# Turned probabilities copied ahead of the cross weights, first heads selected ahead of the second low part, in a fused decoder layer

**Profile.** How to read it: one execution, slowest core, us unless ns; L and a number is a source line. 1 busy time by engine, 2 the same in 40 slices (tenths; PEclk the granted TensorE clock), 3 DMA queues, 4 the chain that set the end, 5 groups by cost and what they waited for, 6 DMA issues and landing times.

```text
span 84.7 us, 1606 instructions; the slowest of 8 cores (83.8 to 84.7 us)
## 1 busy us (share of the span) xinstructions
PE 72.4 (85%) x604; PEld 55.9 (66%) x604; DVE 40.2 (47%) x131; ACT 35.0 (41%) x94; POOL 36.6 (43%) x43
## 2 busy tenths in 40 slices
PE   5949999999999976869999999999989887996510
PEld 4729999977878845757876688646745763863210
DVE  0027444659989579480303251030335478575340
ACT  6043443259823799942285127516510202311020
POOL 5800003298503019920995999999970000000000
PEclk9999999999999999999999999999999999999985
DMA  0988999999999999984000000000000000000001
GB/s 7 280 167 266 297 273 311 310 353 327 332 334 304 352 318 323 305 295 196 25 8 0 0 0 0 0 0 8 0 0 0 0 0 0 0 8 0 0 0 62
DMA packets 4279, 11.57 MB, mean 137 GB/s; under 512 B 432, under 2 KB 816, under 8 KB 3760
## 3 DMA queue, kind: packets, MB, share of 16 engines
q1 hardware_dynamic: 4272, 11.47, 43.2%
HBM read 11.34 MB, written 0.13 MB: 135 GB/s over the span
## 4 chain that ended last, share of the span: by engine, by line
PE 55%; DVE 21%; ACT 8%; issue 8%; DMA 5%; DVEq 0%; ACTq 0%
PE bank L317 14%; PE bank L355 9%; DMA first_sb<-first 5%; PE bank L364 4%; DVE neg_max_sb L668 3%; DVE junk_dve_sb L739 3%; PE bank L477 3%; PE bank L296 2%; PE bank L502 2%; PE bank L459 2%; PE bank L437 2%; PE bank L332 2%; PE bank L279 2%; PE bank L258 2%; DVE v_sb L693 1%
## 5 line engine op out<-in xcount | busy, mean ns | idle before, releaser
L234 PE MATMUL bank<-zeros_sb 128*128 128x256 bf16 x93 | 13.4, 301 | 0.9 <-DVE zeros_sb L714 0.9
L317 PE MATMUL bank<-fn_hl_sb,xwk_hl_sb 128*128 128x512 f32 x48 | 13.1, 408 | 1.1 <-issue 1.1
L234 PEld LDWEIGHTS bank<-zeros_sb 128*128 128x128 bf16 x93 | 9.8, 112 | 3.2 <-DVE zeros_sb L714 0.9
L317 PEld LDWEIGHTS bank<-fn_hl_sb,xwk_hl_sb 128*128 128x128 f32 x48 | 8.4, 188 | 3.2 <-issue 1.7
L355 PE MATMUL bank<-x_hl_sb,wk_hl_sb 128*128 128x256 f32 x48 | 7.9, 339 | 1.2 <-ACT x_hl_sb L539 1.2
L355 PEld LDWEIGHTS bank<-x_hl_sb,wk_hl_sb 128*128 128x128 f32 x48 | 7.7, 249 | 1.7 <-ACT x_hl_sb L539 1.7
L549 ACT ACTIVATE probs_sb<-bank,neg_max_sb 128x128 f32<-128x128 f32 (+1 forms) x16 | 6.6, 438 | 2.8 <-DVE neg_max_sb L668 2.8
L862 POOL TENSOR_TENSOR wv_hl_sb<-wv_sb,wv_hl_sb 128x512 fp32r<-128x512 f32 x4 | 5.6, 1406 | 3.2 <-ACT wv_hl_sb L539 3.2
L862 POOL TENSOR_TENSOR xwk_hl_sb<-xwk_sb,xwk_hl_sb 128x512 fp32r<-128x512 f32 x4 | 5.0, 1291 | 4.1 <-ACT xwk_hl_sb L539 4.1
L894 POOL TENSOR_TENSOR first_sb<-first_sb,rows_sb 128x512 f32<-128x512 f32 x4 | 5.0, 1288 | 3.9 <-DMA first_sb<-w_gate_up 3.9
L900 POOL TENSOR_SCALAR fn_sb<-fn_sb,ctx_rms_sb 128x512 f32<-128x512 f32 x4 | 6.3, 1566 | 0.0
(11 more groups left out here) (163 smaller groups left out, 132.7 us busy)
## 6 DMA issues: line engine op xcount, KB each, us to landing
rows_sb<-rows SPq DMA_DIRECT2D x1, 1216.0 KB, 18.9
first_sb<-first SPq DMA_DIRECT2D x3, 384.0 KB, 5.1
wq_sb<-wq SPq DMA_DIRECT2D x4, 256.0 KB, 9.3
wv_sb<-wv SPq DMA_DIRECT2D x4, 256.0 KB, 9.7
fn_sb<-ctx_rows SPq DMA_DIRECT2D x4, 256.0 KB, 10.7
xwk_sb<-xwk SPq DMA_DIRECT2D x1, 1024.0 KB, 13.4
wo_sb<-wo SPq DMA_DIRECT2D x1, 1024.0 KB, 16.0
xwq_sb<-xwq SPq DMA_DIRECT2D x1, 1024.0 KB, 21.5
```

The costliest lines, as they stand in the source:

```text
L234: pe.matmul(dst[:, 0:2 * P], zeros[:].to_broadcast([P, P]), zeros[:].to_broadcast([P, 2 * P]), start=True, stop=True)
L317: ins = pe.matmul(x_bank[f % 2][:], w_hl["xwk"][:, s, k, f * P:(f + 1) * P], fn_hl[:, m, k], start=(i == 0), stop=(i == len(steps) - 1))
```

**Timings so far.**

- Time, median of 2 runs: 89.91 us (87.42 to 92.41)
- Profiled execution's own time: 86.91 us
- Its span, slowest core: 84.7 us (83.8 to 84.7 over the 8 cores)
- Busy: PE, PEld, DVE, ACT, POOL: 72.4, 55.9, 40.2, 35.0, 36.6 us
- Granted TensorE clock, all cores: 0.980 to 0.995
- The same, core 0, 24 to 43 us and 64 to 80 us: 1.00
- The same, core 0, 80 to 84 us (PE busy 0.38 us of 4): 0.73
- Chain that ended last: PE 55%, DVE 21%, ACT 8%, issue 8%, DMA 5%

**Computes.**

```python
x = layernorm(x + attn(x))       # causal self attention, 32 heads of 16
x = layernorm(x + xattn(x, ctx)) # one head of 512, rmsnorm on context, Q and K
x = layernorm(x + ffn(x))        # quantised gate/up (256), silu, quantised down

# xattn
features_n = rmsnorm(features, fn_w)
Q = rmsnorm(text @ Wq.T + bq, qn_w)
K = rmsnorm(features_n @ Wk.T + bk, kn_w)
attended = softmax(Q @ K.T / sqrt(512)) @ features_n
```

**Patch.** On ScalarE the turned copies 2 and 3 go ahead of all four cross weights, and weights 2 and 3 go behind the last exponentials and context parts. On VectorE the selection of the first heads and two score maxima go ahead of the second context low part. On TensorE the sixth group of transposes goes ahead of the first cross keys, which then run as 12 matmuls in one piece. No instruction is added or removed.

```diff
@@ TensorE
             turn_probs(4)
-            cross_keys(0, 0, 6)
             turn_probs(5)
-            cross_keys(0, 6, 12)
+            cross_keys(0, 0, 12)
             mix(2)
@@ ScalarE
             exps(5)
+            turn(2)
+            turn(3)
             context_high(1)
             act.wait_ge(loaded["xwk"], 16)
             high("xwk", 0)
             high("xwk", 1)
-            turn(2)
-            turn(3)
+            exps(6)
+            context_high(2)
+            context_high(3)
+            exps(7)
             high("xwk", 2)
             high("xwk", 3)
-            exps(6)
-            exps(7)
-            context_high(2)
-            context_high(3)
             turn(4)
@@ VectorE
             context_low(0)
-            context_low(1)
             select_heads(0)
             score_max(6)
             score_max(7)
+            context_low(1)
             shares_of(2)
             select_heads(1)
```

**Forecast.** A chain shared by ScalarE, VectorE and TensorE bounds 28 to 36.8 us, then TensorE; -0.04 - 0.33 + 0.2 gives about -0.1 to -0.2 us on a span of 84.7, so 87.0 us, range 86.1 to 88.5.

**Effect.** Change in run time: +1.4%.

The changed kernel takes 88.26 us (median of 11 runs, 87.9 to 88.87), the kernel before 87.03 us on the same chip (10 runs). The ratio is 1.0137, with a 95% interval of 1.0099 to 1.0176: the change costs about 1.2 us. The forecast was 87.0 us, slightly faster. The chip has a slower state in some executions, so ratios and counts of core spans go by the fast ones alone, while medians are over all runs.

A forecast was written before the change was run, and what follows sets the result against it.

The forecast's parts named there:

- the gap before the second mix: TensorE's 1.30 us idle until the first heads are selected; second mix to begin near 31.25 instead of 32.49, about 1.2 us earlier.
- ScalarE's list of work: ScalarE without idle time from 28.8 to about 36.4 us; the same work precedes the cross keys, last weight ready near 36.7.
- start of the cross keys: First cross matmuls on TensorE to start near 36.75 us, as before at 36.79; term of -0.04 us.
- idle about 2 us in one piece: TensorE before the cross keys: about 2 us idle in one piece, given as what could make the granted clock fall.
- the strongest way to slower: Granted clock falls after TensorE's idle; twelve cross matmuls at half clock add 3.1 us, 90.1 us; slower by over 2%: 0.11.
- stall on GpSimd: GpSimd's last low half ready at 38.7 to 38.9 us, eighth cross matmul wants it at 38.6: stall of 0.1 to 0.3.
- sixth transposes out of the string: Sixth transpose, which split the cross keys at 38.26 us, now runs in TensorE's gap before them; gain of 0.33 us.

**Why the prediction was wrong.**

**The main cause.** The change costs 1.2 us because TensorE's idle time came together into one stretch of 1.97 us before the cross keys, and after it the granted clock fell from 1.00 to 0.50 on some of the cores, for most of the twelve cross matmuls (on core 0 from about 37.3 to 40.7 us). They took 4.52 us on such a core and 3.45 us on one whose clock held, 1.07 us more. That this is the cause was shown by filling the stretch with 12 dummy matmuls and touching nothing else: the time went from 88.26 to 87.05 us (from 1.0137 to 0.9997 of the kernel before), with all cores at 1.00 through the cross keys. Splitting the string of matmuls instead left it at 88.54 us, 1.0127 of the kernel before.

**What was right.** The prediction said that the gap before the second mix would close, that ScalarE's list of work would pin the start of the cross keys where it was, that TensorE would idle about 2 us in one piece there (1.97 measured), and that GpSimd's late low halves would stall the eighth cross matmul. Each is in the trace, the stall on the cores whose clock held. It also named the fall of the clock after that stretch as the strongest way to slower.

**The step that failed.** The sum that gave 87.0 us has no term for the clock, whose fall was worth 1.07 us. The prediction named its fall, but left it out of the sum without giving a reason, and gave all outcomes slower by over 2% a chance of 0.11. Two idle stretches of 1.30 and 1.11 us and one of about 2 us thus counted the same. They aren't: with two stretches all eight cores stayed at 1.00 through the cross keys in the profile, with one it fell on three. Over 19 executions before and 9 after, core spans of 85.05 us or more went from 8 of 152 to 36 of 72. As the slowest of eight cores is what counts, and each execution had three to five such cores, every execution paid. That 88.26 us still lies inside the stated 86.1 to 88.5 us is owed to the width of the range: the sum points the other way, and the fall as it was priced would have led out of the range.

**The size of that step.** The prediction priced the fall at 3.1 us, all twelve matmuls at double their time, and so at 90.1 us. Against a core whose clock held it cost 1.07 us. The price of one matmul was nearly right: 0.43 us from start to start at 0.50, against 0.24 us at 1.00 (2.93 us for twelve in one piece without a stall, in the kernel with weights 2 and 3 moved back), 1.8 times. Two other things made it smaller. The clock was down for only 3.4 us of the 4.52, so seven matmuls ran wholly at 0.50 and two in part: the string lengthened by 1.59 us (4.52 against 2.93), not by 3.1. And 0.52 us of that lay already in the 3.45 us of a core whose clock held, through its stall on GpSimd; the slowed core 0 shows no such stall, as it reached the eighth matmul later. With 1.1 us in place of 3.1, the slow outcome would have lain within 2%, near 88.1 us.

**The small terms.** Core 1 before the change:

```profile
29.55 0.66 PE L246 MATMUL bank<-k_t_sb,q_heads_sb 64*128 64x256 f32 x4
...
35.86 1.63 PE L317 MATMUL bank<-fn_hl_sb,xwk_hl_sb 128*128 128x512 f32 x6 [1.10 <-issue]
...
39.15 0.34 PE L269 MATMUL bank<-shares_sb,consts_sb 128*64 128x64 f32 x4
```

On this core, whose clock held, the stretch from the last score matmuls of the fourth chunk to the third mix went from 9.60 to 9.83 us (39.64 - 29.81 after it), +0.23, where the sum said -0.1 to -0.2. Its parts:

| | predicted | measured, core 1 |
|---|---|---|
| start of the cross keys | -0.04 | +0.07 |
| sixth transposes out of the string | -0.33 | -0.36 |
| stall on GpSimd | +0.1 to +0.3 | +0.52 |

The string with the transposes in it took 3.29 us (39.15 - 35.86), without them and without a stall 2.93 us (with weights 2 and 3 moved back), so the transposes were priced well. The stall is the term that was too small: it shows as 0.20 us of idle time, but the string lengthened by 0.52 us (3.45 against 2.93). Why by so much more than the idle time stays open. With the clock held by filling, this +0.23 is not resolved in the times (87.05 against 87.19 us).

**Where the gain went.** The earlier selection and turned copies did gain 1.37 us at the second mix on core 1 (forecast: about 1.2), and the rest of the change gave it back by putting weights 2 and 3 last on ScalarE. With those two conversions alone moved back, the idle stretch was 1.07 us, the clock held, and the kernel took 85.87 us, 1.3 us less than before the change. So one move of the reorder turned a gain of 1.3 us into a loss of 1.2.

The Trainium skill, "TensorE: Matmul & The Clock Gate", section "The HAM clock gate", lists two states of the array's clock, 1.2 GHz when idle and 2.4 GHz when busy, set by how busy TensorE has been recently; the windows here agree, with 0.50 and 1.00 on core 0. The same section of the Trainium skill says that the monitor runs freely and isn't aligned to the start of a kernel. That would make the same stretch cost one core its clock and leave another's alone, as cores 0 and 1 show; no run here tests it.

**What to carry to other kernels.**

When a reorder merges TensorE's idle stretches, look at the longest one that results, not only at their sum, and put the fall of the clock into the sum when it nears the 2 us that cost it here; a kernel that runs on eight cores pays as soon as one core falls. Price it by the matmuls that start while the clock is down (here about eight of twelve, at 0.43 us instead of 0.24), and take off the waits for other engines that the slower string hides (here 0.5 us). Where the stretch can't be shortened, a few dummy matmuls into an idle bank can hold the clock, here at no cost that the times resolve; better is to find which item at the end of another engine's list is holding TensorE, here two weight conversions.

**What the runs showed of the hardware.**

- A single idle stretch of 1.97 us, where TensorE is otherwise busy, was enough for the granted clock to fall to 0.50 on about half of the cores (35 of 72, counted by a mean clock below 0.98). Two of 1.30 and 1.11 us with 3.2 us of matmuls between them, and single ones of 1.07 to 1.34 us and of 0.62 us, were not, in the profiles taken. Length alone doesn't decide it: 2.29 us cost two cores of eight their clock, and near the kernel's start 1.80 us cost one core its clock where 1.93 us cost another execution nothing.
- The fall comes after TensorE is busy again: on core 0 TensorE resumed at 36.46 us at 1.00, and the clock was 0.66 on average between 37 and 38 us and 0.50 from then to 40 us. On the other slowed cores it fell 0.04 to 1.2 us after TensorE had resumed. The rows to look at are those behind the idle stretch.
- At a granted clock of 0.50, float32 matmuls of 128x512 started 0.43 us apart, against 0.24 us at 1.00: 1.8 times.
- A stall of 0.20 us inside a string of twelve such matmuls lengthened the string by 0.52 us (3.45 against 2.93).
